# Split high and low products in stage 3 of a graph layer kernel, with gathers moved to its end

### Which function is being tuned?

```python
edge_index = jnp.stack([src, dst])
h = jnp.maximum(_layernorm(x), 0.0)
x = x + L0(h, edge_index, edge_attr_256, ...)
#   L0: msg = relu(h[src] + edge_attr); a = h + sum of msg at dst
#       a @ W1 + b1, batch norm over all rows, relu, @ W2 + b2,
#       two norms over all rows, relu, + h
h = jnp.maximum(_layernorm(x), 0.0)
#   L1: self_term = h @ W; msg = h @ M
#       agg = segment_sum(msg[src], dst); relu(self_term + agg)
x = x + L1(h, W, M, src, dst)
```

### What was edited?

In stage 3, `W` is split once and every turned group is split by ScalarE (high part, `hTh`) and VectorE (the rest, `hTl`) into values of type float32r, and the product with `W` becomes three float32r products for each half of the channels: high by high, high by low, low by high. The product runs one step later (lag 7), and so do the addition into `orr` (lag 8) and its store (lag 9). The turned groups alternate between two PSUM places. `gr` moves into the rooms of `W1s` and `W2s`. At the end of stage 3 twenty tiles of source rows, not eight, are gathered, into `xh_kept`, and nobody waits for them there. In stage 4 all source rows live in `xh_kept`, and the scatter of a tile is issued 26 tiles after its gather, not 13. The last stores of stages 2 and 3 are not waited for at the end of their stage but where the next needs them, and the three closing products of zeros in stage 1 are gone.

```diff
-                pe.wait_ge(vec_loaded, 16 * 9)
-                pe.transpose(pair[2][:, 0, 0:24], vec_rows[:], ident[0:24, 0:24]).then_inc(vec_turned, 1)
-                pe.matmul(G[:, :], zeros[:, 0:P], zeros[:, 0:512], start=False, stop=True, skip_group_check=True)
-                for b in B:
-                    pe.matmul(b[:, :], zeros[:, 0:P], zeros[:, 0:512], start=False, stop=True, skip_group_check=True)
...
                 sp.wait_ge(slots_clear, 16 * ET)
-                for s in range(AU):
-                    sp.wait_ge(y_out[s], 16 * (-(-(NG - s) // AU) - KEPT // AU))
-                for s in range(NU):
-                    sp.wait_ge(xh_out[s], 16 * (-(-(NG - s) // NU) - KEPT // NU))
...
+        EARLY = 20
+
+        def wait_for_stores(eng):
+
+            for s in range(AU):
+                eng.wait_ge(y_out[s], 16 * (-(-(NG - s) // AU) - KEPT // AU))
+            for s in range(NU):
+                eng.wait_ge(xh_out[s], 16 * (-(-(NG - s) // NU) - KEPT // NU))
...
+        def source_rows(s):
+
+            return xh_kept[:, s // T, s % T, :]
+
+        def gr(f):
+
+            return (W1s, W2s)[f][:].rearrange("p a b -> p (a b)")[:, 0:KC * GC].rearrange("p (a b) -> p a b", a=KC)
...
+        def turned(f, c):
+
+            return pair[1][:, c, :] if f == 0 else bank[c][:, :]
...
-                    late = back(at, 8)
...
+                wait_for_stores(sp)
...
-                for s in range(OL):
-                    sp.wait_ge(o_out[s], 16 * (-(-(NG - s) // OL)))
...
+                wait_for_stores(pool)
...
                 for s in range(RU):
                     pool.wait_ge(x1_out[s], 16 * (-(-(NG - s) // RU)))
                 pool.nop(nofuse=True)
                 for t in range(EARLY):
-                    pool.indirect_dma_start(early_rows(t), None, x1_table[:, :],
+                    pool.indirect_dma_start(source_rows(t), None, x1_table[:, :],
                                             bass.IndirectOffsetOnAxis(ap=index[:, t, 0:1], axis=0),
-                                            bounds_check=NODES - 1, oob_is_err=False).then_inc(early_in, 16)
-                pool.wait_ge(early_in, 16 * EARLY)
+                                            bounds_check=NODES - 1, oob_is_err=False).then_inc(s4_in[t], 16)
...
                         for c in range(KC):
-                            last = act.activation(gr[:, f, c, 0:m], y[:, c, 0:m], ACT.Relu,
+                            last = act.activation(gr(f)[:, c, 0:m], y[:, c, 0:m], ACT.Relu,
                                                   bias=gnQ[:, c:c + 1], scale=gnP[:, c:c + 1])
                         last.then_inc(g_done, 1)
...
@@ -1504,7 +1522,7 @@
                         act.wait_ge(h1t_made, k + 1)
                         after(act, u_made, k - 1)
                         for c in range(KC):
-                            last = act.activation(h1T[:, s, c, 0:n], pair[1][:, c, 0:n], ACT.Copy)
+                            last = act.activation(hTh[:, s, c, 0:n], turned(s, c)[:, 0:n], ACT.Copy)
                         last.then_inc(h1t_kept, 1)
...
-                    seven = back(at, 7)
...
+                    eight = back(at, 8)
+                    if inside(eight, NG):
+                        k = eight[0]
+                        s, used = ring(eight, OL)
+                        b, _ = ring(eight, RU)
                         p, n = group_shape(k)
                         dve.wait_ge(u_made, k + 1)
                         after(dve, o_out[s], 16 * used)
                         dve.scalar_tensor_tensor(out=flat(orr[:, s, :, :], p, n), in0=flat(pair[2][:, :, :], p, n),
                                                  scalar=0.0, in1=flat(x1r[:, b, :, :], p, n),
                                                  op0=ALU.max, op1=ALU.add).then_inc(o_done, 1)
+                    six = back(at, 6)
+                    if inside(six, NG):
+                        k = six[0]
+                        s, _ = ring(six, 2)
+                        n = columns(k)
+                        dve.wait_ge(h1t_kept, k + 1)
+                        after(dve, u_made, k - 1)
+                        for c in range(KC):
+                            last = dve.tensor_tensor(hTl[:, s, c, 0:n], turned(s, c)[:, 0:n],
+                                                     hTh[:, s, c, 0:n].bitcast(FP32), ALU.subtract)
+                        last.then_inc(h1t_low, 1)
...
+                wait_for_stores(dve)
+                dve.wait_ge(ws_high, 1)
+                dve.tensor_tensor(Wsl[:], Ws[:], Wsh[:].bitcast(FP32), ALU.subtract).then_inc(ws_low, 1)
+                rounds(dve, step, NG, UW, 1, 8)
...
+                        if is_int(k) and k < 5:
...
-                        after(pe, h1t_kept, k)
+                        after(pe, h1t_low, k - 1)
                         for c in range(KC):
                             for j in range(n):
-                                last = pe.transpose(pair[1][:, c, j * p:j * p + p],
+                                last = pe.transpose(turned(s, c)[:, j * p:j * p + p],
                                                     h1r[0:p, s, j, c * P:(c + 1) * P], ident[0:p, 0:p])
                         last.then_inc(h1t_made, 1)
...
+                    seven = back(at, 7)
...
+                        p, n = group_shape(k)
+                        if is_int(k) and k == 0:
+                            pe.wait_ge(ws_low, 1)
+                        pe.wait_ge(h1t_low, k + 1)
                         after(pe, o_done, k)
                         for j in range(n):
-                            for c in range(KC):
-                                last = pe.matmul(tile_of(pair[2], j)[0:p, :], h1T[:, s, c, j * p:j * p + p],
-                                                 Ws[:, c, :], start=c == 0, stop=c == KC - 1)
+                            parts = [(t, w, c) for c in range(KC) for t, w in ((hTh, Wsh), (hTh, Wsl), (hTl, Wsh))]
+                            for i, (t, w, c) in enumerate(parts):
+                                last = pe.matmul(tile_of(pair[2], j)[0:p, :], t[:, s, c, j * p:j * p + p],
+                                                 w[:, c, :], start=i == 0, stop=i == len(parts) - 1)
                         last.then_inc(u_made, 1)
...
-        XU = 28
-        LATE = 13
+        LATE = 26
...
-                for t in range(ET + LATE):
-                    if EARLY <= t < ET:
+                for t in range(EARLY, ET + LATE):
+                    if t < ET:
                         gather(t)
+                    if t == LATE:
+                        for s in range(OL):
+                            pool.wait_ge(o_out[s], 16 * (-(-(NG - s) // OL)))
                     if t >= LATE:
                         scatter(t - LATE)
...
-                        if not is_early(t):
-                            dve.wait_ge(s4_in[s], 16 * (used if s < EARLY else used + 1))
+                        dve.wait_ge(s4_in[s], 16 * (used + 1))
...
```

More of the change, by code:

```diff
@@ L823, in _, with add @@
                 pe.wait_ge(ones_made, 1)
-                def add(o, a, b):
-                    return pe.matmul(o, a, b, start=False, stop=False, skip_group_check=True)
+                def add(o, a, b, stop=False):
+                    return pe.matmul(o, a, b, start=False, stop=stop, skip_group_check=True)
                 def group(at):
@@ L837, in group @@
                         h = hr[0:p, s, j, 0:CH + 1]
-                        add(G[:, 0:CH + 1], h[:, 0:P], h)
-                        last = add(G[:, CH + 1:CH + 2 + P], h[:, P:CH], h[:, P:CH + 1])
+                        end = is_int(k) and k == NG - 1 and j == n - 1
+                        add(G[:, 0:CH + 1], h[:, 0:P], h, end)
+                        last = add(G[:, CH + 1:CH + 2 + P], h[:, P:CH], h[:, P:CH + 1], end)
                     last.then_inc(gram_done, 1)
+                    if is_int(k) and k == NG - 1:
+                        pe.wait_ge(vec_loaded, 16 * 9)
+                        pe.transpose(pair[2][:, 0, 0:24], vec_rows[:], ident[0:24, 0:24]).then_inc(vec_turned, 1)
                 def edge(at):
@@ L848, in edge @@
                         q = e_q[:, s, 0:CH + 1]
-                        add(B[0][:, 0:CH + 1], e_tot[:, s, 0:P], q)
-                        add(B[1][:, 0:CH + 1], e_tot[:, s, P:CH], q).then_inc(corr_done, 1)
+                        end = is_int(t) and t == ET - 1
+                        add(B[0][:, 0:CH + 1], e_tot[:, s, 0:P], q, end)
+                        add(B[1][:, 0:CH + 1], e_tot[:, s, P:CH], q, end).then_inc(corr_done, 1)
                     four = back(at, 4)
@@ L910, in gnn_kernel @@
         a2_in = [sem(f"a2_in{s}") for s in range(AU)]
-        y_out = [sem(f"y_out{s}") for s in range(AU)]
-        xh_out = [sem(f"xh_out{s}") for s in range(NU)]
+        y_out = [nc.alloc_semaphore(f"y_out{s}") for s in range(AU)]
+        xh_out = [nc.alloc_semaphore(f"xh_out{s}") for s in range(NU)]
         blank_made = sem("blank_made")
```

(71 more changed lines are left out.)

### Where does the old version spend its time?

The page is one execution under the profiler, slowest core; times in us unless marked ns, Lnnn a source line. Parts: engine busy times, 40 slices in busy tenths (PEclk is TensorE's granted clock), DMA queues, the critical chain, the costliest instruction groups (busy, mean ns, idle before and its releaser), DMA issues. The chain is left out here.

```text
span 2464.6 us, 49485 instructions
## 1 busy us (share of the span) xinstructions
PE 2361.1 (96%) x12271; PEld 2011.2 (82%) x12271; DVE 2055.4 (83%) x5707; ACT 1713.1 (70%) x3449; POOL 1710.7 (69%) x1599
## 2 busy tenths in 40 slices
PE   7999998799999999999999999979998989989997
PEld 5888886588888888888888888859987989969876
DVE  8999997599888888888888888957776767759986
ACT  6999997466666666666666666548887878846654
POOL 5777776677777666677667766527776767747776
PEclk8999999899999999999999999989999999999999
DMA  8889985323444444443444444369999999645663
GB/s 255 284 275 277 279 275 162 121 59 126 167 159 148 147 153 161 152 145 146 164 152 144 144 161 152 129 237 411 411 411 404 405 387 396 256 157 163 170 170 114
DMA packets 255790, 531.59 MB, mean 216 GB/s; under 512 B 55280, under 2 KB 142601, under 8 KB 255650
## 3 DMA queue, kind: packets, MB, share of 16 engines
q1 hardware_dynamic: 195250, 459.36, 51.1%
q0 software_dynamic: 59808, 70.24, 10.5%
q10 hardware_dynamic: 592, 0.54, 0.1%
HBM read 340.23 MB, written 286.84 MB: 254 GB/s over the span
## 5 line engine op out<-in xcount | busy, mean ns | idle before, releaser
L1011 POOL DMA_INDIRECT ar<-sum_table,idx x392 | 462.9, 1181 | 177.7 <-issue 96.5
L1058 ACT ACTIVATE r<-pair,bnC,bnA 128x512 f32<-128x512 f32 x392 | 305.9, 781 | 377.5 <-PE pair L1259 375.1
L1458 POOL DMA_INDIRECT x1d_table<-x1r,slot x392 | 383.9, 979 | 150.3 <-issue 115.0
L1166 DVE CAST rH<-r 128x512 fp32r<-128x512 f32 x392 | 388.5, 991 | 94.2 <-ACT r L1058 94.2
L1684 PE MATMUL pair<-Ws,h1T 128*128 128x256 f32 x1568 | 358.5, 382 | 6.0 <-DVE orr L1592 4.6
L1684 PEld LDWEIGHTS pair<-Ws,h1T 128*128 128x128 f32 x1568 | 291.2, 191 | 47.3 <-issue 10.6
L1275 PE MATMUL bank<-rH,W2h 128*128 128x512 f32 (+1 forms) x784 | 305.2, 389 | 1.8 <-ACT yr L1072 1.8
L1275 PE MATMUL bank<-rL,W2h 128*128 128x512 f32 (+1 forms) x784 | 305.3, 389 | 0.0
L1275 PE MATMUL bank<-rH,W2l 128*128 128x512 f32 (+1 forms) x784 | 304.4, 388 | 0.0
L1175 DVE TENSOR_TENSOR rL<-r,rH 128x512 fp32r<-128x512 f32 x392 | 273.9, 699 | 13.5
L826 PE MATMUL bank<-hr 128*128 128x257 f32 (+1 forms) x1568 | 274.3, 329 | 9.8 <-ACT hr L525 9.8
(11 more groups left out here) (246 smaller groups left out, 5240.1 us busy)
## 6 DMA issues: line engine op xcount, KB each, us to landing
xr<-in_x SPq DMA_DIRECT2D x186, 512.0 KB, 3.8
x_table<-x1r SPq DMA_DIRECT2D x97, 512.0 KB, 14.7
out<-orr SPq DMA_DIRECT2D x97, 512.0 KB, 14.4
xh_table<-xr SPq DMA_DIRECT2D x89, 512.0 KB, 2.6
yT_table<-yr SPq DMA_DIRECT2D x89, 512.0 KB, 3.3
xh_kept<-xh_table SPq DMA_DIRECT2D x57, 512.0 KB, 16.4
y_stays<-yT_table SPq DMA_DIRECT2D x57, 512.0 KB, 16.1
xhr<-xh_table SPq DMA_DIRECT2D x32, 512.0 KB, 15.3
```

The lines of the kernel that those rows point to most:

```text
L1011: pool.indirect_dma_start(ar[0:p, s, j, :], None, sum_table[:, :], bass.IndirectOffsetOnAxis(ap=idx[0:p, s, j:j + 1], axis=0), bounds_chec ...
L1058: act.activation(r32[:, m, 0:n], z_ps[m][:, 0:n], ACT.Relu, bias=bnC[:, m:m + 1], scale=bnA[:, m:m + 1]).then_inc(r_kept, 1)
L1166: dve.tensor_copy(rH[:, s, m, 0:n], r32[:, m, 0:n]).then_inc(rh_kept, 1)
L1458: pool.indirect_dma_start(x1d_table[:, :], bass.IndirectOffsetOnAxis(ap=slot[0:p, part, s * T + j:s * T + j + 1], axis=0), x1r[0:p, s, j, ...
```

### How fast was the old version?

| | TensorE | VectorE | ScalarE | GpSimd | DMA share | GB/s |
|---|---|---|---|---|---|---|
| whole span, busy | 2361.1 us (96%) | 2055.4 us (83%) | 1713.1 us (70%) | 1710.7 us (69%) | | 216 |
| stage 3, 1900 to 2000 us | 100.00 | 78.73 | 88.11 | 75.56 | 1.03 | 404 |
| stage 3, 2100 to 2150 us (of 50) | 50.00 | 39.06 | 44.23 | 36.91 | 0.65 | 251 |
| stage 4, 2200 to 2300 us | 99.17 | 95.55 | 64.99 | 72.47 | 0.61 | 172 |
| stage 4, 2300 to 2400 us | 96.91 | 88.05 | 59.42 | 77.07 | 0.61 | 169 |

### What did the forecast say?

VectorE's chain through ScalarE's copy, no longer TensorE, was taken to bound stage 3's groups. The sum 2469.5 + 29 (stage 3) - 3 (its tail) - 8 (stage 4) - 6.5 (boundaries) gave 2481 us, range 2458 to 2500 us.

### Did it help?

The edit hardly moved the run time (+0.13%).

The changed kernel takes 2472.61 us (median of 32 runs, 2466.53 to 2476.29) against 2469.5 us before (median of 32 runs, 2465.0 to 2471.78). The ratio is 1.0013 with a 95% interval of 1.0007 to 1.0018, so it is slower by 2 to 4 us, which is less than 0.2%. The profiled execution took 2473.54 us, the profile's span is 2471.9 us.

The account below looks back on a forecast made before the run.

Parts of the forecast that it names:

- The group of stage 3: Steady group of stage 3: VectorE's 2.95 us, 0.24 us gap, ScalarE's copy 1.07 us, then 0.06 and 1.18 us; 5.5 us.
- The 29 us of stage 3: Stage 3: each of 97 groups becomes 0.3 us longer, so the stage loses 29 us.
- The tail of stage 3: End of stage 3, a chain of product and addition: gives back some 3 us.
- Stage 4: Stage 4: with twelve gathers moved into stage 3's tail, TensorE instead of GpSimd's issues sets the pace; about 8 us less.
- The seams: Boundaries between stages lose waits: some 2.5 us each behind stages 1 and 3, 1.5 us behind stage 2.
- The other side: Stage 3: ScalarE's copy comes early enough to hide, loss only 8 us, time 2460 us; faster by over 0.2% had 0.22.

### Why was the prediction right in direction and too large in size?

I forecast 2481 us, 11.5 us over before; measured were 2472.61 us, 3.1 us over before. That lies within 0.2% of the kernel before, to which I gave a chance of 0.15, against 0.63 for slower by more.

The main cause of the outcome: a loss in stage 3 and gains elsewhere nearly cancel. The split product makes stage 3 18 us longer, because VectorE must wait for ScalarE's copy in nearly every group (85 times) before it can subtract; with the float32 product put back and all else kept, the kernel took 2454.58 us instead of 2472.61 us, against 2468.95 us before in the same set of runs. All the rest of the change gains 14 us by these medians. Most of that is stage 4, 10.0 us shorter with scatters issued 26 tiles after their gathers: with the scatters back at 13 tiles the kernel took 2479.57 us, 7.0 us more. The seams behind stages 1 and 2 give 1 to 4 us and 1 us. (The single profiles differ by 7.3 us, the medians of 32 runs by 3.1 us; the medians are what counts, and the parts below, read from single profiles, do not add up to them exactly.)

**The group of stage 3, right.** The changed group ran as a chain through two engines: VectorE's addition, statistics and aggregation, then ScalarE's copy of the high part, then VectorE's subtraction. I put it at 5.5 us: 2.95 us of VectorE's part, 0.24 us to ScalarE's copy, 1.07 us for the copy, 0.06 us and 1.18 us for the subtraction. It measured 5.48 us, with VectorE idle for 0.23 us in front of the subtraction. With ScalarE's copy moved ahead of its root, and nothing else, the group took 5.17 us and the kernel 2456.16 us, 16 us less, so that this chain is the cause and not the amount of work. In that order the split costs next to nothing against the float32 product (2456.16 us and 2454.58 us, four runs each, whose times overlap). The work itself was a little over-rated: I had 5.28 us for it, where 5.17 us were enough. The Trainium skill, "VectorE: DVE Perf Modes", section "The TRN2 errata", gives VectorE 120 cycles plus one per element at 0.96 GHz from PSUM to SBUF, an estimate of 0.66 us for 512 elements; the trace has two such subtractions in 1.29 us, which agrees.

**The 29 us of stage 3, the step that failed.** I let stage 3 lose 97 x 0.3 = 29 us, as if every group had been 5.2 us long before. It lost 18.1 us between the profiles, and 18.0 us came back between the medians when the float32 product did. The steady group of before was 5.19 us, but the mean of its groups was 518.5 / 97 = 5.35 us. From the 30th to the 47th group it took 5.54 us, and VectorE waited for stores of `out` to land, 26.3 us in 18 places. There the longer group of 5.48 us cost nothing: the 17 groups became 1.0 us shorter, not 4.8 us longer. The kernel with the float32 product back took 5.58 us a group in this stretch and the one with the copy ahead 5.63 us, though elsewhere they ran at 5.20 and 5.17 us, and in both VectorE waited for the same stores. So the DMA queues set some 5.5 to 5.6 us there, whichever engine sets the pace elsewhere. The account: 0.28 us x 97 = 27.4 us before rounding, less 5.8 us in these groups, less some 3.5 us in the first eight groups and at the two turns of the loop, where both kernels stall alike, leaves about 18.1 us. I had read the DMA share of 1.03 as a bound on what a faster product could win, and had not asked where it already held the kernel back. The share alone would not have told: it was also 1.03 between 1900 and 2000 us, where the groups before took 5.2 us. The starts of one instruction over the whole stage, and the waits for stores, do.

**The tail of stage 3, wrong.** I expected 3 us back from the cheaper product, once the last groups only run out; it gave 0.3 us. A step of the tail did get shorter, 4.52 us against 5.10 us between additions into `orr`, but the product now runs one step later, so there is one step more.

**Stage 4, right size, wrong part.** I expected 8 us from twelve more gathers moved to the end of stage 3, because GpSimd then has fewer issues to make. Stage 4 became 10.0 us shorter, but with eight early gathers instead of twenty it was as short (244.2 us against 244.4 us) and the kernel as fast (2472.75 us). That the size came out nearly right is luck. With the scatters at 13 tiles again, and twenty early gathers, stage 4 took 252.1 us, 2.3 us less than before, which the twelve gathers may account for where the scatters stay early. It is the order of issues, not their number. While both are issued in turn, GpSimd needs 2.66 us for a gather and a scatter, slower than TensorE's 2.39 us per tile, in all versions. What counts is how far the gathers are ahead when this begins. A gather stands in the queue behind the scatter of an earlier tile, which waits for its result. With 13 tiles that lead ran out: before, the 9th tile's gather was issued 15.0 us ahead of VectorE's statistics of that tile, and from the 57th tile on gathers came 4 to 4.5 us ahead; results came every 2.40 us up to the 43rd tile and every 2.55 us from there on, and VectorE waited for source rows, 16.5 us in all. With 26 tiles the lead was still 26 us at the 98th tile, results came every 2.39 us nearly to the end, and the wait was gone. The later scatters are then done after the last gather at 1.3 us each, faster than results come.

**The seams, half wrong.** I gave 2.5 us to the seam behind stage 1, where three closing products of zeros (six passes of TensorE) are gone, 1.5 us to the one behind stage 2 and 2.5 us to the one behind stage 3, where stores are no longer waited for. Behind stage 1, TensorE's first product of stage 2 with `W1s` began 6.5 us after its last sum of stage 1 in the kernel before, and 4.3 to 4.5 us after it in five profiles without the closing products. But in all five the granted clock stood at 0.5 (1.2 GHz) for a part of these first eight products, after TensorE had been idle for some 4 us, and they took 5.2 to 5.4 us. In the kernel before, where TensorE worked on the zeros and was then idle for 3.14 us, the clock stood at 1.00 (2.4 GHz) and they took 3.7 us. Counted to the first product with the high part of `W1` (`W1h`), the seam took 27.8 us before, 26.6 us in the changed kernel's profile and 24.2 to 24.5 us in the other four, so 1 to 3.6 us are gained and 2.5 us lie inside. The seam behind stage 2 is in these rows, VectorE's first instruction behind it in the kernel before and in the changed one:

```profile
1627.43 0.55 DVE L1604 BATCH_NORM_AGGREGATE y_parts<-yst 128x2 f32<-128x42 f32 x2 [3.07 <-PEq L164]
1624.75 0.55 DVE L1635 BATCH_NORM_AGGREGATE y_parts<-yst 128x2 f32<-128x42 f32 x2 [1.20 <-PEq L164]
```

VectorE's idle time fell by 1.9 us there, near the 1.5 us of the forecast, but the splitting of `W`, which follows (VectorE's part of it takes 0.69 us), takes back some of it: from VectorE's last work of stage 2 to the first x1 addition it is 1.1 us less. The seam behind stage 3 grew by 0.9 us. With eight early gathers it was 5.9 us, 1.9 us shorter than before: not waiting for the stores did help there, and the twelve gathers took back more than that.

**The other side.** I named 2460 us for the case that ScalarE's copy comes early enough to hide. The program order did not let it, but the run with the copy moved ahead of the root is that case, and took 2456.16 us. Its groups cost nothing against the kernel before (518.9 us from first to last x1 addition, against 518.5 us), where I had given them 8 us.

### What carries over to other kernels?

A cost per group is to be multiplied by the number of groups whose pace that engine sets, not by all of them: list the starts of one instruction over the whole stage, and leave out the stretch in which something else, here the landing of stores, already holds the groups. When work moves to another engine, follow the fixed order of both engines through one step; swapping two parts of ScalarE's step was worth 16 us here, nearly what the split had cost. For a queue that is slower than its consumer for a limited time, count the lead with which it starts, and let what it owes others (the scatters) wait.

### What did the runs show of the hardware?

- Twelve more indirect gathers issued ahead of a barrier of all engines made the stretch around it 2.7 us longer: 5.9 us with eight gathers (one profile), 8.5 to 9.0 us with twenty (four profiles). No engine waited for a count that they raise, and in the changed kernel the last was issued at 2205.17 us, before the last addition into `orr` at 2207.08 us. What the barrier waits for is not shown.
- Two stretches with the same DMA share of 1.03 and nearly the same rate (411 and 404 GB/s) ran at different paces, 5.54 us a group from 1779 to 1873 us and 5.2 us from 1900 to 2000 us. Nor is the share a measure of delay: a 512 KB load into `xh_kept` landed 16.4 to 16.9 us after its issue in the kernel before and 14.0 to 15.1 us in the changed one, at a share of 1.03 in both.
- With six passes of zeros and 3.14 us of idle time ahead of them, eight TensorE instructions of 512 columns took 3.70 us at a granted clock of 1.00; without the zeros and after 3.99 us of idle time they took 5.40 us, a part of them at 0.5. One profile with the zeros stands against five without, and no run tested the zeros alone, so that they held the clock up is not shown.
- A float32r product of 256 columns started every 0.12 us at a granted clock of 1.00 (2.4 GHz), three of them (0.36 us) replacing two float32 passes whose 16 took 3.62 us. The Trainium skill, "TensorE: Matmul & The Clock Gate", section "Step-by-step: what each phase is for", has one column per cycle, an estimate of 0.107 us for 256; the trace has a little more.
